# Layer 0's rotary neighbours by VectorE shuffles, and the query projection computed beside the value

**Profile.** How to read it: one execution, slowest core, us unless ns; L and a number is a source line. 1 busy time by engine, 2 the same in 40 slices (tenths; PEclk the granted TensorE clock), 3 DMA queues, 4 the chain that set the end, 5 groups by cost and what they waited for, 6 DMA issues and landing times. The chain is left out here.

```text
span 1007.8 us, 18138 instructions
## 1 busy us (share of the span) xinstructions
PE 867.0 (86%) x6643; PEld 422.8 (42%) x6651; DVE 689.8 (68%) x2066; ACT 569.1 (56%) x833; POOL 156.3 (16%) x132
## 2 busy tenths in 40 slices
PE   6578789999899999998888988898998888899775
PEld 2112224434334343344434545444454545454443
DVE  5483566676766757666758676787878696966676
ACT  2386675675756757664666454455656555556311
POOL 1000002213012030122101303021212111111130
PEclk9688999999999999999999999999999999999988
DMA  6220131121411214112050222204040504040200
GB/s 242 80 72 1 31 138 48 49 84 48 133 47 38 95 49 131 48 38 95 1 179 1 86 95 85 74 18 142 13 147 1 158 1 150 10 120 28 75 5 19
DMA packets 51735, 72.36 MB, mean 72 GB/s; under 512 B 3284, under 2 KB 49148, under 8 KB 49340
## 3 DMA queue, kind: packets, MB, share of 16 engines
q1 hardware_dynamic: 51356, 69.71, 21.6%
q10 hardware_dynamic: 288, 1.45, 0.4%
HBM read 53.90 MB, written 17.26 MB: 71 GB/s over the span
## 5 line engine op out<-in xcount | busy, mean ns | idle before, releaser
L481 ACT ACTIVATE prob<-ps 128x1024 f32<-128x1024 f32 (+3 forms) x512 | 419.9, 863 | 218.0 <-PE ps L1074 116.4
L1089 PE MATMUL ps<-prob,vals 128*32 128x512 f32 (+3 forms) x2048 | 238.6, 535 | 7.3 <-ACT prob L481 4.3
L890 DVE SCALAR_TENSOR_TENSOR work<-work,ps 128x512 f32<-128x512 f32 x136 | 93.4, 687 | 88.0 <-ACT work L536 87.4
L1233 PEld LDWEIGHTS ps<-down,work 128*128 128x128 f32 x1088 | 140.7, 194 | 17.4 <-issue 1.3
L536 ACT ACTIVATE work<-ps 128x512 f32<-128x512 f32 x136 | 81.1, 596 | 114.1 <-PE ps L1212 112.9
L1233 PE MATMUL ps<-down,work 128*128 128x128 f32 x1088 | 143.8, 278 | 0.1
L1068 PE MATMUL ps<-q_st,k_st 32*128 32x512 f16 (+3 forms) x1024 | 118.2, 350 | 25.6 <-ACT prob L481 15.8
L1210 PE MATMUL ps<-f_hi,up_hi 128*128 128x512 f16 x272 | 105.3, 387 | 25.1 <-DVE work L890 6.9
L449 POOL TENSOR_TENSOR work<-work 128x512 f32<-128x512 f32 x56 | 72.7, 1299 | 227.2 <-DVE work L896 227.2
L1211 PE MATMUL ps<-f_lo,up_hi 128*128 128x512 f16 x272 | 103.4, 380 | 0.0
L1212 PE MATMUL ps<-f_hi,up_lo 128*128 128x512 f16 x272 | 103.3, 380 | 0.0
(11 more groups left out here) (178 smaller groups left out, 922.6 us busy)
## 6 DMA issues: line engine op xcount, KB each, us to landing
k_st<-k_rows SPq DMA_DIRECT2D x16, 512.0 KB, 3.9
q_st<-q_rows SPq DMA_DIRECT2D x16, 512.0 KB, 3.8
work<-g_rows SPq DMA_DIRECT2D x4, 2048.0 KB, 7.7
gate_cols<-g_rows SPq DMA_DIRECT2D x4, 2048.0 KB, 7.7
work<-g_rows SPq DMA_DIRECT2D x4, 1536.0 KB, 6.6
gate_cols<-g_rows SPq DMA_DIRECT2D x3, 1536.0 KB, 6.5
k_rows<-khi SPq DMA_DIRECT2D x32, 128.0 KB, 2.4
q_rows<-qhi SPq DMA_DIRECT2D x32, 128.0 KB, 3.1
```

The costliest lines, as they stand in the source:

```text
L481: A(prob[:, j % 3, 2 * half:2 * half + 2, q0:SEQ], ps[:, 2 * half:2 * half + 2, q0:SEQ], ACT.Exp, scale=SCORE_SCALE[layer]).then_inc(sems[ ...
L890: V.scalar_tensor_tensor(u[:, k % 2, :], th[:, k % 2, :], 1.0, ps[:, AB, :], ALU.add, ALU.mult).then_inc(a_read, 1)
L1089: last = mm(ps[32 * hh:32 * hh + 32, OB, q0:SEQ], vh, prob[:, j % 3, hh, q0:SEQ], start=kb == 0, stop=kb == NT - 1)
L1233: done = mm(ps[:, LAST_BANKS[k] if whole else YB, b * P:(b + 1) * P], v[:, k % 4, b * P:(b + 1) * P], down[:, n * P:(n + 1) * P], start=wh ...
```

**Old kernel.**

| what | value |
|---|---|
| median of three runs | 1013.39 us (1009.68 to 1017.11) |
| the profiled execution | 1009.84 us, span 1007.8 us |
| PE busy | 867.0 us (86%) |
| VectorE (DVE) busy | 689.8 us (68%) |
| ScalarE (ACT) busy | 569.1 us (56%) |
| granted TensorE clock, mean | 0.973 |
| one swapped key matmul, 128x512 float32 | two records, median 0.59 us each, starts 0.43 us apart |

**Reference program.**

```python
def _rope(x, cos, sin):
    xv = x.reshape(b, s, d // 2, 2)
    x0, x1 = (xv[..., 0], xv[..., 1])
    out = jnp.stack([x0 * cos - x1 * sin, x1 * cos + x0 * sin], axis=-1)
    return out.reshape(b, s, d)
...
ct_q = x @ Wd_q_w + Wd_q_b
qt_c = heads(ct_q @ Wu_q_w + Wu_q_b)
qt_r = heads(_rope(ct_q @ Wq_r_w + Wq_r_b, cos, sin))
query = qt_c + qt_r
ct_kv = x @ Wd_kv_w + Wd_kv_b
kt_c = heads(ct_kv @ Wu_k_w + Wu_k_b)
kt_r = heads(_rope(x @ Wk_r_w + Wk_r_b, cos, sin))
key = kt_c + kt_r
value = heads(ct_kv @ Wu_v_w + Wu_v_b)
```

**Change tried.** The second matmuls with swapped weights go. For the key and for the query a VectorE `stream_shuffle` copies the first matmul's PSUM bank into `ropeB` with neighbours within 32 partitions exchanged; the cosine product still reads PSUM, and the sine product now reads `ropeB`. The piece `a_query` is gone: its plain query projection is issued in `a_value`, in bank BB where the swapped query matmul was, and VectorE sums the query there, ahead of the values. In the tables, halves of all other pieces stay as they are.

```diff
     prepare=(
-        {3: "a_stats", ... 16: "a_key", 17: "a_split_k",
-         22: "a_value", 24: "a_query", 25: "a_split_q", ...},
+        {3: "a_stats", ... 16: "a_key", 17: "a_split_k",
+         22: "a_value", 25: "a_split_q", ...},
...
-    0: {0: "... a_key a_value a_split_k a_query a_split_q ..."},
-    1: {0: "...", 2: "a_key", 3: "a_split_k", 4: "a_value", 6: "a_query", 8: "a_split_q", ...
+    0: {0: "... a_key a_value a_split_k a_split_q ..."},
+    1: {0: "...", 2: "a_key", 3: "a_split_k", 4: "a_value", 8: "a_split_q", ...
...
-            a_latent="A", a_rope_k="AB", a_key="AB", a_value="AB", a_query="A", ...
+            a_latent="A", a_rope_k="A", a_key="AB", a_value="AB", ...
...
+PAIRED = [k ^ 1 for k in range(32)]
...
-                    def rope_part(i, name, rope, col, table, bank):
+                    def rope_parts(i, name, bank, col):
                         full, read, c = ((a_full, a_read, "A"), (b_full, b_read, "B"))[bank == BB]
-                        dve.wait_ge(full, use(c, i, name))
-                        V.scalar_tensor_tensor(rope[:, 0:SEQ], ps[:, home(i, name, bank), :], bcol[:, col:col + 1], table[:],
-                                               ALU.add, ALU.mult).then_inc(read, 1)
+                        src = ps[:, home(i, name, bank), :]
+                        dve.wait_ge(full, use(c, i, name))
+                        step(V.stream_shuffle(ropeB[:, 0:SEQ], src, PAIRED))
+                        V.scalar_tensor_tensor(ropeA[:, 0:SEQ], src, bcol[:, col:col + 1], cosT[:],
+                                               ALU.add, ALU.mult).then_inc(read, 1)
+                        settle()
+                        link(V.scalar_tensor_tensor(ropeB[:, 0:SEQ], ropeB[:, 0:SEQ], bcol[:, col + 1:col + 2], sinT[:],
+                                                    ALU.add, ALU.mult))
                         dve.wait_ge(read, use(c, i, name))
...
                                 elif name == "a_rope_k":
-                                    rope_part(i, name, ropeA, 2, cosT, AB)
-                                    rope_part(i, name, ropeB, 3, sinT, BB)
+                                    rope_parts(i, name, AB, 2)
                                 elif name == "a_key":
-                                    rope_sum(i, name, 1, kf, "key_made")
-                                    rope_part(i, name, ropeA, 5, cosT, BB)
+                                    rope_sum(i, name, AB, 1, kf, "key_made")
+                                    rope_parts(i, name, BB, 5)
                                 elif name == "a_value":
-                                    rope_part(i, name, ropeB, 6, sinT, BB)
+                                    rope_sum(i, name, BB, 4, qf, "query_made")
                                     values0(i)
-                                elif name == "a_query":
-                                    rope_sum(i, name, 4, qf, "query_made")
...
                                 elif name == "a_rope_k":
                                     free(i, name)
                                     mm(ps[:, AB, :], w_k[:, 0, :], xnT[:], start=True, stop=True).then_inc(a_full, 1)
-                                    mm(ps[:, BB, :], w_k[:, 1, :], xnT[:], start=True, stop=True).then_inc(b_full, 1)
...
                                 elif name == "a_value":
                                     free(i, name)
-                                    mm(ps[:, home(i, name, BB), :], w_q[0:64, 2, :], ctT[0:64, :], start=True, stop=True)\
+                                    mm(ps[:, home(i, name, BB), :], w_q[0:64, 0, :], ctT[0:64, :], start=True, stop=True)\
                                         .then_inc(b_full, 1)
...
-                                elif name == "a_query":
-                                    free(i, name)
-                                    mm(ps[:, home(i, name, AB), :], w_q[0:64, 0, :], ctT[0:64, :], start=True, stop=True).then_inc(a_full, 1)
```

More of the change, by code:

```diff
@@ L68 @@
         {3: "a_stats", 5: "a_norm", 10: "a_turn", 13: "a_latent", 15: "a_rope_k", 16: "a_key", 17: "a_split_k",
-         22: "a_value", 24: "a_query", 25: "a_split_q", 27: "a_norms", 29: "a_peak a_flag", 31: "a_shift"},
+         22: "a_value", 25: "a_split_q", 27: "a_norms", 29: "a_peak a_flag", 31: "a_shift"},
         {1: "a_stats", 6: "a_norm", 8: "a_turn a_qkv", 11: "a_square a_rms", 13: "a_rope", 17: "a_gain",
@@ L81 @@
 SPECIAL = {
[L82 to L85, removed]
+    0: {0: "a_stats a_norm a_turn a_latent a_rope_k a_key a_value a_split_k a_split_q a_norms a_peak a_flag a_shift"},
+    1: {0: "a_stats a_norm a_turn a_latent a_rope_k", 2: "a_key", 3: "a_split_k", 4: "a_value", 8: "a_split_q", 9: "a_norms", 10: "a_peak", 11: "w_split", 12: "a_flag", 23: "a_shift", 24: "w_ternary",
         26: "w_turn"},
@@ L88 @@
         17: "a_turn a_latent f_norm", 19: "a_rope_k f_split", 21: "f_logits", 23: "a_key f_scores",
-        25: "a_split_k a_value a_query a_split_q", 26: "a_norms a_peak", 27: "f_choose0", 28: "f_choose1",
+        25: "a_split_k a_value a_split_q", 26: "a_norms a_peak", 27: "f_choose0", 28: "f_choose1",
         30: "f_choose2 f_gates", 31: "a_flag a_shift"},
@@ L111 @@
 USES = dict(f_out01="AB", f_out23="AB", f_turn="A", f_project="B", f_split="A", f_logits="B", f_gates="B", x="AB", a_turn="B",
-            a_latent="A", a_rope_k="AB", a_key="AB", a_value="AB", a_query="A", a_norms="AB", a_peak="A", a_qkv="AB",
+            a_latent="A", a_rope_k="A", a_key="AB", a_value="AB", a_norms="AB", a_peak="A", a_qkv="AB",
             a_transpose="AB", w_turn="A")
@@ L124 @@
 LAST_BANKS = (YB, 0, 1, 2, 3, OB, AB)
-SPARE = dict(a_key={AB: 0, BB: 1}, a_value={AB: 2, BB: 3}, a_query={AB: OB})
+SPARE = dict(a_key={AB: 0, BB: 1}, a_value={AB: 2, BB: 3})
+PAIRED = [k ^ 1 for k in range(32)]
 HEAD_C, F_C, A_C, O_C = (0, 80), (80, 84), (84, 88), (88, 92)
@@ L633, in norm_apply, with rope_sum @@
                         last.then_inc(sems[name], 1)
-                    def rope_part(i, name, rope, col, table, bank):
+                    def rope_parts(i, name, bank, col):
+                        full, read, c = ((a_full, a_read, "A"), (b_full, b_read, "B"))[bank == BB]
+                        src = ps[:, home(i, name, bank), :]
[6 more added lines that the diff above has]
+                                                    ALU.add, ALU.mult))
+                        dve.wait_ge(read, use(c, i, name))
+                    def rope_sum(i, name, bank, col, dst, made):
                         full, read, c = ((a_full, a_read, "A"), (b_full, b_read, "B"))[bank == BB]
                         dve.wait_ge(full, use(c, i, name))
-                        V.scalar_tensor_tensor(rope[:, 0:SEQ], ps[:, home(i, name, bank), :], bcol[:, col:col + 1], table[:],
-                                               ALU.add, ALU.mult).then_inc(read, 1)
+                        V.scalar_tensor_tensor(ropeA[:, 0:SEQ], ps[:, home(i, name, bank), :], bcol[:, col:col + 1],
+                                               ropeA[:, 0:SEQ], ALU.add, ALU.add).then_inc(read, 1)
                         dve.wait_ge(read, use(c, i, name))
[L643 to L647, removed]
                         V.tensor_tensor(dst[:], ropeA[:, 0:SEQ], ropeB[:, 0:SEQ], ALU.add).then_inc(sems[made], 1)
```

**Outcome.** The kernel needs nearly the same time, 0.32% more.

Over 20 runs each, the changed kernel takes 1016.35 us (median, 1012.44 to 1017.88) and the kernel before 1012.49 us (1009.28 to 1017.2). The ratio is 1.0032, 95% interval 1.0019 to 1.0044: slower by about 3 us. The profiled execution of the changed kernel spans 1016.0 us, 8.2 us more than before; a part of that is not the change's, as shown further down.

What follows compares the result with a forecast made beforehand. TensorE's in-order queue was taken as the limit, paced by releases of two PSUM banks shared with VectorE. Five stages losing 0 to 3.5 us, stage 0 losing 1 to 2, stages 1 and 2 winning one: 1015.5 us, range 1004 to 1023.

Steps and rivals of the forecast that it cites:

- the likeliest case: Whole kernel: 2 us slower, 1015.5 us, out of altogether 0 to 5 us slower.
- The removed matmuls don't count in full: At the key's rotation the removed matmul filled PE's waiting time; counting in full in stages 1 to 7 would give 12 us.
- A shuffle costs about 0.7 us: On VectorE: each added shuffle estimated at 0.7 us, from 0.68 and 0.75 us of other full-width passes.
- At the key's rotation about 0.4 us is lost: Steady stage, key's rotation: next expert's matmul starts 0.7 us later, free bank BB gives some back, about 0.4 us lost.
- At the key piece 0.7 to 1.4 us is lost: Steady stage, key piece: 0.7 us lost surely, up to 1.4, with bank BB awaited and more passes queued on VectorE.
- the two reasons named: Key piece: bank BB is already awaited; shuffle and sine product stand ahead of other VectorE work; together 0.7 to 1.4 us lost.
- At the query 1.1 us is won: Steady stage, query: the 0.86 us matmul and some 0.25 us of wait go, 1.1 us won.
- Five steady stages lose 0 to 3.5 us: Sum of key's rotation, key piece and query: 0 to 0.7 us lost a stage, over five stages 0 to 3.5 us.
- Stage 0 loses 1 to 2 us: Stage 0: key's low part falls some 2 us later, stores of keys and queries queue behind it, 1 to 2 us lost.
- Stages 1 and 2 win a us: Stages 1 and 2, which have no experts: a us won.
- the 0.3 us that I credited to the free bank: Key's rotation: bank BB, now free, gives back some of the 0.7 us delay, leaving about 0.4 us lost.

**Why the prediction was right in sign and size, and where a step missed.**

The prediction was 1015.5 us, 2 us slower in the likeliest case; measured were 1016.35 us and 3.2 us slower by the ratio (1.0032, 1.0019 to 1.0044). A *steady stage* below is the time from one fetch of the placed queries to the next, as the mean of the four from stage 3's fetch to stage 7's, all at full clock. AB and BB are the two PSUM banks that these pieces share.

The main cause is the place of the key's shuffle. It stands on VectorE ahead of the cosine product that frees bank AB, and the next expert's matmul, queued right behind on PE, needs that bank: it starts 2.58 us after the rotation's matmul where it was 1.97. With only the key's half of the change the kernel took a ratio of 1.0037 to before and a steady stage 64.38 us; with only the query's half 0.9982 and 63.60 us (before 63.66, the whole change 64.40). With the key's shuffle kept but moved behind that product, the stage fell to 63.79 us and the kernel to a ratio of 0.9978. (That shuffle read a table instead of the bank, so this shows what the hold costs and is no finished kernel.) Over five stages those 0.61 us are 3.1 us; the rest of the fall lies in stages 1 and 2, and its cause is open.

Point by point:

- *The removed matmuls don't count in full, as PE would have waited anyway.* Right. In a steady stage PE's records fell by 2.24 us, its waits for the cosine product rose by 2.1 us, and the stage grew by 0.74. With both shuffles left out altogether a stage was only 0.40 us shorter than before. The Trainium skill says in "Perfetto Trace Analysis", section "Identifying the Most-Contended Engine", that matmul busy share is a poor measure of how close a kernel is to its limit. The trace agrees: PE went from 86% to 84% busy in a slower kernel.
- *A shuffle costs about 0.7 us.* Right: its record is 0.72 us, and the next pass starts 0.62 us after the shuffle's start. The Trainium skill, "VectorE: DVE Perf Modes", section "The perf-mode tier table", has the shuffle in the slowest mode from either memory, at about 2400 ns for 2048 elements. The 0.72 us for 512 elements fits a pass of the same class as the other full-width ones (0.69 to 0.75 us).
- *At the key's rotation about 0.4 us is lost, as the free bank BB gives some back.* This is the term that was mis-sized: it is 0.72 us. The second expert group's matmuls do start only 0.33 us late, but the key piece on PE needs both banks, and the chain that sets it runs over the first group. The first group's matmuls start 0.61 us late, ScalarE's activation of them 0.61 us, and VectorE's product, ahead of which VectorE was idle for 1.06 us, 0.72 us; the second group's product stands behind it on VectorE. The key piece waits 0.61 us for that product, where it waited 0.21. With the key's shuffle moved behind the release it came 5.27 us after the rotation, without any shuffle 5.27 us too, in the changed kernel 5.88 and before 5.16.
- *At the key piece 0.7 to 1.4 us is lost.* Right, 0.89 us up to the router's logits, but of the two reasons named only one holds. The longer hold of bank BB was free: with that shuffle moved behind the release as well, a stage was 0.17 us longer. What costs is the row of passes on VectorE. From the key piece to the transposes of the router's input it took 5.47 us before, 6.12 with the query's sine product moved there and no shuffle, 6.73 with the shuffle ahead of the release and 6.90 with it behind.
- *At the query 1.1 us is won.* Nearly: 0.96 us. The next expert matmul starts 1.26 us sooner and PE gives 0.3 back in a later wait.
- *Five steady stages lose 0 to 3.5 us.* Just above the upper end: stage 3 lost 0.68 us from its key rotation to its fetch, and the four behind it, read at full clock, 2.95 us.
- *Stage 0 loses 1 to 2 us, by the key's low part.* Right in cause, 2.15 us in size. With the low part put back ahead of the value piece in stage 0, the queries went out at 29.75 us (before 29.62, changed 31.77) and the ratio to before fell from 1.0032 to 1.0013. The values stood ahead of the low part before the change too; what is new ahead of it are the query's shuffle and sum.
- *Stages 1 and 2 win a us.* From stage 0's fetch of queries to stage 3's key rotation it was 1.56 us less; no run separates these stages, which run partly at half the clock.

So the total came out close in part by luck: the losses in stage 0 and in the five stages and the gain in stages 1 and 2 were all larger than in the likeliest case, and partly cancel (2.15 + 3.63 - 1.56 is the 4.22 us by which the changed kernel's profile is behind at stage 7's fetch).

What stays open: the kernel with the query's half alone was expected 1 to 3 us slower and came out at 0.9982 (0.9958 to 1.0005), and the one without shuffles gained 7.4 us where its steady stages explain about 2. From stage 0's fetch to stage 3's key rotation the query's half took 125.59 us, the kernel without shuffles 122.48, the one with both shuffles moved 122.92 and the one with the key's moved 122.45 (before 126.47, key's half alone 126.49, whole change 124.91). But the last three of these variants also fetched stage 0's queries 2.6 to 4.6 us later than the kernel before, so only part of this shows at stage 3's fetch: 191.19, 193.41 and 190.77 us against 192.14. Why they are shorter there was not tried.

**What to carry to other kernels.**

When an engine is freed of work, look at what its next instruction waits for: if that is a buffer which the work's new owner must release, the new pass lengthens exactly that wait. Put the pass that frees a shared bank first and everything that can run from SBUF behind it; the Trainium skill, "Perfetto Trace Analysis", section "Matmuls", advises to rotate matmul groups through banks so that the reading of one overlaps the next, and here one 0.62 us pass ahead of a release in a two-bank rotation cost 0.61 us a stage. (In this kernel the real shuffle reads the bank itself, so it can't simply be moved; a version that computes the right neighbours without the hold was not tried.) And follow a delay along the whole chain, over every engine, before crediting what comes free beside it: the 0.3 us that I credited to the free bank did not reach the key piece, which waits for a product queued on VectorE behind the first group's, and that one was 0.7 us late.

**What the runs showed of the hardware.**

The granted clock fell from 2.4 to 1.2 GHz for spells of 3.4 us inside layer 1, where PE was busy 88% of the time in the kernel before and the code was the same in all eight kernels. Layer 1's eight fetches span:

| spells of 3.4 us | profiles | span, us |
|---|---|---|
| none | kernel before; whole change with stage 0's order put back | 378.8; 379.1 |
| one | query's half alone; no shuffles; both moved | 378.7; 379.1; 379.9 |
| two | key's half alone; key's shuffle moved | 382.0; 381.5 |
| three | whole change | 382.8 |

So two profiles of these kernels can differ by 4 us without any difference in the code there, as much as the change itself, and stages have to be compared at one level of the clock. The longest fall comes from stage 0 on, when PE waits most of the time (busy 6.85 us of the 22 from 18 to 40 before): from about 22 to 42 us before, from about 20 to 47.5 us after.

In three of the eight profiles (key's half alone, no shuffles, both moved) the clock was at 1.2 GHz already from about 12 to 19 us. In the 4 us before, from 8 to 12, PE was busy 1.66 to 1.75 us there, and 2.22 to 3.13 us in the other five. VectorE's first rotary pass began at 17.01 to 17.09 us in those three and at 15.05 to 15.32 in the others, so stage 0's fetches have to be compared from that pass on.
